# A decoder layer whose self-attention scores are computed from stacked high and low parts

## What was changed

The change holds queries and keys of self-attention as a high and a low float32r part. Both are turned once (four turns for the queries, one for the keys, no longer four), split by ScalarE and VectorE, written by DMA to DRAM scratch and read back so that the contraction dimension of 128 holds, for each of two heads, high-high, low-high, high-low and low-low rows of 16. One slot's scores are then two float32r products of 256 columns. The block-diagonal tiles and the stacked queries are doubled, and the zero half of the key tiles is written once. Projections of queries and keys move one item earlier, the columns of the projection weights are reordered on the host, and the key parts for cross-attention move to other slots. In the last cross group and the feed-forward stage some copies, subtractions and turns change their order.

```diff
-            def turn_block(b, j):
-                if j == 0:
-                    pe.wait_ge(k_rep_ready, b + 1)
-                    pe.wait_ge(q_tok_ready, b + 1)
-                if j >= 2:
-                    pe.wait_ge(qT_ready, 4 * b + j - 1)
-                    pe.wait_ge(bd_ready, 4 * b + j - 1)
-                to = bank[BLOCK_BANK[j]]
-                pe.transpose(to[:, 0:P], q_tok[:, bass.ts(j, P)], ident)
-                pe.transpose(to[:, P:2 * P], k_rep[:, bass.ts(j, P)], ident).then_inc(blkT_ready, 1)
+            def turn_queries(b):
+                pe.wait_ge(q_tok_ready, b + 1)
+                for j in range(4):
+                    mm = pe.transpose(bank[0][:, bass.ts(j, P)], q_tok[:, bass.ts(j, P)], ident)
+                mm.then_inc(qk_turned, 1)
+            def turn_keys(b):
+                pe.wait_ge(k_tok_ready, b + 1)
+                pe.transpose(bank[1][:, 0:P], k_tok[:, :], ident).then_inc(qk_turned, 1)
             def self_scores(b, g):
                 s, j = slot_of(b, g), g // 2
-                pe.wait_ge(qT_ready, 4 * b + j + 1)
-                pe.wait_ge(bd_ready, 4 * b + j + 1)
+                pe.wait_ge(q_stacked, 64 * (b + 1))
+                pe.wait_ge(k_stacked, 32 * (b + 1))
                 if counted(s - 1):
                     pe.wait_ge(masked, s - 1)
-                pe.matmul(bank[2 + g % 2][:, :], qT[:, j, :],
-                          bd[:, j, bass.ts(g % 2, NE), :], start=True, stop=True).then_inc(scores_ready, 1)
+                for i in range(2):
+                    a = 2 * (g % 2) + i
+                    mm = pe.matmul(bank[2 + g % 2][:, bass.ts(i, 2 * P)], qS[b % 2][:, 4 * a + j, :],
+                                   bd[b % 2][:, g, :, :].rearrange("p h t -> p (h t)"), start=True, stop=True,
+                                   skip_group_check=True)
+                mm.then_inc(scores_ready, 1)
...
+            def q_spill(n, l):
+                if l:
+                    sp.wait_ge(qk_l_ready, 2 * n + 1)
+                else:
+                    sp.wait_ge(qk_h_ready, 2 * n + 1)
+                    if n > 0:
+                        sp.wait_ge(q_stacked, 64 * n)
+                for hp in range(2):
+                    sp.dma_start(q_d[hp, l], (qk_l if l else qk_h)[64 * hp:64 * hp + 64, 0:4, :]
+                                 .rearrange("p j t -> p (j t)").bitcast(F32)).then_inc(q_spilled, 16)
+            def k_spill(n, l):
...
+                for r in range(2):
+                    sp.dma_start(k_d[l, r], (qk_l if l else qk_h)[:, 4, :].bitcast(F32)).then_inc(k_spilled, 16)
+            def q_stack(n):
+                sp.wait_ge(q_spilled, 64 * (n + 1))
+                if n >= 2:
+                    sp.wait_ge(scores_ready, 8 * (n - 1))
+                for hp in range(2):
+                    for r in range(2):
+                        at = 64 * hp + 32 * r
+                        sp.dma_start(qS[n % 2][at:at + 32, :, :].rearrange("p s t -> p (s t)").bitcast(F32),
+                                     q_d[hp].rearrange("l (d a) x -> (l d) (a x)", a=4)).then_inc(q_stacked, 16)
+            def k_stack(n):
+                sp.wait_ge(k_spilled, 64 * (n + 1))
+                if n < 2:
+                    sp.wait_ge(bd_cleared, 2)
+                else:
+                    sp.wait_ge(scores_ready, 8 * (n - 1))
+                for hp in range(2):
+                    sp.dma_start(bd[n % 2][64 * hp:64 * hp + 64, :, hp, :].bitcast(F32),
+                                 k_d.rearrange("l r (d g) t -> (l r d) g t", g=NG)).then_inc(k_stacked, 16)
...
+            for b in range(NB - 1):
+                if b == 0:
+                    sp.wait_ge(wqkv_l_ready, KT)
+                q_spill(b + 1, 0)
+                q_spill(b + 1, 1)
+                if b + 2 < NB:
+                    wk_load(b + 2)
+                k_spill(b + 1, 0)
+                k_spill(b + 1, 1)
+                q_stack(b + 1)
+                k_stack(b + 1)
+                if b + 3 < NB:
+                    x_load(b + 3)
...
-                    if g == 0 and not first:
-                        self_values(b - 1, 1)
+                    if g == 0:
+                        if not first:
+                            self_values(b - 1, 1)
+                        if not last:
+                            turn_queries(b + 1)
+                    if g == 1:
+                        if not last:
+                            turn_keys(b + 1)
+                        if not first:
+                            self_out(b - 1, 0, 2)
+                    if g == 2 and not first:
+                        self_out(b - 1, 2, NE)
...
+                    if b + 2 < NB:
+                        if g == 4:
+                            project_q(b + 2, 0, 1)
+                        if g == 5:
+                            project_q(b + 2, 1, KT)
+                        if g == 7:
+                            project_kv(b + 2)
                     if not last:
-                        if g == 0:
-                            project_q(b + 1, 0 if first else 2, KT)
-                        if g == 1:
-                            project_kv(b + 1)
-                        for h, k in {3: ((0, 0), (0, 1), (0, 2)), 4: ((0, 3),), 5: ((1, 0), (1, 1)),
-                                     6: ((1, 2), (1, 3))}.get(g, ()):
+                        for h, k in {2: ((0, 0),), 3: ((0, 1), (0, 2), (0, 3)), 6: ((1, 0), (1, 1), (1, 2)),
+                                     7: ((1, 3),)}.get(g, ()):
                             key_part(b + 1, h, k)
...
-            def block_diagonal(b, j):
-                dve.wait_ge(qT_ready, 4 * b + j + 1)
...
-                dve.tensor_tensor(bd[:, j, :, :], bcast(bank[BLOCK_BANK[j]][:, P:2 * P], 8, False),
-                                  bcast(bmask, P, True), ALU.mult).then_inc(bd_ready, 1)
+            def qk_rest(b, i):
...
+                dve.tensor_tensor(l, src, h.bitcast(F32), ALU.subtract).then_inc(qk_l_ready, 1)
...
+                    if b == 7:
+                        rebuild(0, 1)
+                        x2_rest(0)
+                        x2_rest(1)
                     add_before(g, b)
                     if b >= 1:
-                        moments_of(NB + b - 1, b - 1, b - 1, cross_added, s)
+                        stats_of(NB + b - 1, b - 1, b - 1, cross_added, s)
                     attended_rest(s)
+                    if b >= 1:
+                        aggregate(NB + b - 1, b - 1)
```

More of the change, by code:

```diff
@@ L46 @@
 EPS = 1e-5
-C_ID, C_MASK, C_BM, C_COS, C_SIN, C_EPS, C_POW, C_ONE = 0, 128, 256, 264, 280, 296, 297, 298
-C_ALL = 426
+C_ID, C_MASK, C_COS, C_SIN, C_EPS, C_POW, C_ONE = 0, 128, 256, 272, 288, 289, 290
+C_ALL = 418
 def counted(value):
@@ L111, in decoder_layer @@
                 wqkv_l = sb("wqkv_l", [P, KT, QKV], F32R, r1)
-                wqkv_r = sb("wqkv_r", [P, 2, QKV], F32, r1)
-                qT = sb("qT", [P, NE, P], F32, r1)
+                with ExitStack() as r6:
+                    wqkv_r = sb("wqkv_r", [P, 2, QKV], F32, r6)
+                qS1 = sb("qS1", [P, 16, P], F32R, r1)
                 v_tok = sb("v_tok", [P, 2, P], F32, r1)
@@ L164, in decoder_layer @@
                 wo_r = sb("wo_r", [P, 2, DM], F32, r3)
-                bd = sb("bd", [P, NE, 8, P], F32, r3)
+                bd1 = sb("bd1", [P, NG, 2, P], F32R, r3)
+                bd0 = sb("bd0", [P, NG, 2, P], F32R, r3)
+                qS0 = sb("qS0", [P, 16, P], F32R, r3)
+                qS, bd = (qS0, qS1), (bd0, bd1)
                 xT_r = sb("xT_r", [P, KT, P], F32, r3)
@@ L175, in decoder_layer @@
                 wk_l = sb("wk_l", [P, KT, P], F32R, r3)
+                qk_h = sb("qk_h", [P, 5, P], F32R, r3)
+                qk_l = sb("qk_l", [P, 5, P], F32R, r3)
             with ExitStack() as r3:
@@ L453, in _ @@
                     wo_load(t // 2 + 2)
+                if t == 13:
+                    q_spill(0, 0)
+                    q_spill(0, 1)
+                if t == 14:
+                    k_spill(0, 0)
+                    k_spill(0, 1)
+                    q_stack(0)
+            k_stack(0)
             sp.wait_ge(wv_l_ready, KT)
@@ L458, in _ @@
             wk_load(1)
-            for b in range(2, NB):
-                x_load(b)
-                wk_load(b)
+            x_load(2)
+            for b in range(NB - 1):
[11 more added lines that the diff above has]
+                    x_load(b + 3)
             def wq_load(g, e):
@@ L776, in _ @@
             pe.wait_ge(v_copied, 8 + 2)
+            project_q(0, 0, KT)
             project_kv(0)
-            project_q(0, 0, KT)
             value_tile(13)
+            pe.wait_ge(consts_in, 16)
+            turn_queries(0)
             value_tile(14)
-            pe.wait_ge(consts_in, 16)
-            turn_block(0, 0)
-            turn_block(0, 1)
+            turn_keys(0)
             value_tile(15)
-            turn_block(0, 2)
+            for k in range(KT):
```

(195 more changed lines are left out.)

64 lines of the change are left out of this document (25 added, 39 removed).

## The computation

```python
def _L0_attn_ref(x, w_qkv, w_o):
    qkv = x @ w_qkv                                # 512 -> 512 + 128 + 128
    # xq: 32 heads of 16; xk, xv: 8 heads of 16; rotary turn of xq and xk
    scores = jnp.einsum('bhsd,bhtd->bhst', xq, keys) * scale
    scores = jnp.where(causal, scores, -jnp.inf)
    probs = jax.nn.softmax(scores, axis=-1)
    out = jnp.einsum('bhst,bhtd->bhsd', probs, values)
    return out @ w_o
...
x = _layernorm(x + _L0_attn_ref(x, L0_attn_w_qkv, L0_attn_w_o))
x = _layernorm(x + _L0_xattn_ref(x, ctx, ctx, Wq, Wk, Wv, Wd))   # 32 heads of 128, 8 key/value heads
x = _layernorm(x + _L0_ffn_ref(x, w1, mean_w1, w2, mean_w2, w3, mean_w3))  # inner width 1792
```

## Where the time went without the edit

| what | value |
|---|---|
| time, median of 3 runs | 987.97 us (987.71 to 988.04) |
| profiled execution: its own time / its span | 986.83 us / 985.0 us |
| busy in the span | PE 950.3, DVE 659.7, ACT 556.0, POOL 516.5 us |
| L699, score product: 128 records | mean 591 ns, 65.1 us summed busy |
| L1896, mask and maximum: 512 records of one head | mean 285 ns |
| L1886, block-diagonal product: 32 records | mean 1216 ns |
| PE busy in 740 to 900 / 900 to 985 us | 155.50 / 75.94 us |

### One profiled run, no edit

One profiled execution on the slowest core, in us unless ns is written; L12 is line 12 of the kernel. 1 busy time (PEld: TensorE's weight loads), 2 busy tenths in 40 slices (PEclk: granted clock), 3 DMA queues, 4 the chain that ended last, 5 costly groups with the idle time before them and its releaser, 6 DMA issues.

```text
span 985.0 us, 15915 instructions
## 1 busy us (share of the span) xinstructions
PE 950.3 (96%) x4686; PEld 756.2 (77%) x4686; DVE 659.7 (67%) x2147; ACT 556.0 (56%) x1693; POOL 516.5 (52%) x501
## 2 busy tenths in 40 slices
PE   7999999999999999999999999999999999999996
PEld 5776666666578888888888888888777788777885
DVE  4656777667744756675747566574788988867657
ACT  4137777676854565464656556465555545545535
POOL 1025555555516656555555655554245678767513
PEclk9999999999999999999999999999999999999998
DMA  6740000000213225142422414242132233222102
GB/s 232 224 140 22 23 23 22 16 19 23 87 38 97 61 80 160 49 140 81 140 81 64 157 49 140 81 140 59 44 137 103 105 128 128 86 87 86 44 1 85
DMA packets 78259, 85.65 MB, mean 87 GB/s; under 512 B 4576, under 2 KB 55904, under 8 KB 78176
## 3 DMA queue, kind: packets, MB, share of 16 engines
q1 hardware_dynamic: 78016, 84.38, 26.5%
q10 hardware_dynamic: 160, 0.26, 0.1%
HBM read 78.34 MB, written 6.29 MB: 86 GB/s over the span
## 4 chain that ended last, share of the span: by engine, by line
PE 78%; DVE 6%; issue 6%; ACT 4%; POOL 3%; DMA 2%; SPq 0%; POOLq 0%; DVEq 0%; ACTq 0%
PE bank L564 15%; PE bank L566 14%; PE bank L565 14%; PE bank L813 5%; PE bank L872 4%; PE bank L875 4%; PE bank L874 4%; PE bank L699 3%; PE bank L1033 2%; PE bank L823 2%; PE bank L1034 2%; PE bank L1035 2%; PE bank L707 2%; PE bank L722 2%; POOL prob L1540 1%
## 5 line engine op out<-in xcount | busy, mean ns | idle before, releaser
L1540 POOL TENSOR_TENSOR prob<-prob,rinv 128x512 f32<-128x512 f32 x128 | 138.5, 1082 | 291.2 <-DVE rinv L1904 291.2
L1138 ACT ACTIVATE prob<-prob,nmax 128x128 f32<-128x128 f32 x512 | 198.6, 395 | 4.2 <-DVE nmax L1896 4.2
L1896 DVE CUSTOM_DVE_ANT_0 prob<-bank,consts 128x128 f32<-128x128 f32 x512 | 117.6, 285 | 36.9 <-issue 36.7
L564 PE MATMUL bank<-wd_h,aT_h 128*128 128x512 f32 x256 | 101.3, 396 | 5.1 <-DVE aT_l L2030 3.2
L2037 DVE TENSOR_TENSOR xs<-bank,xs 128x512 f32<-128x512 f32 x64 | 44.1, 689 | 89.7 <-PE bank L566 89.7
L566 PE MATMUL bank<-wd_h,aT_l 128*128 128x512 f32 x256 | 99.9, 390 | 0.0
L565 PE MATMUL bank<-wd_l,aT_h 128*128 128x512 f32 x256 | 99.9, 390 | 0.0
L1138 ACT ACTIVATION_READ_ACCUMULATOR prob<-prob,nmax 128x1 f32 x512 | 99.3, 194 | 0.0
L1221 ACT ACTIVATE aT_h<-bank 128x512 fp32r<-128x512 f32 x64 | 38.1, 596 | 92.4 <-PE bank L566 90.6
L2030 DVE TENSOR_TENSOR aT_l<-bank,aT_h 128x512 fp32r<-128x512 f32 x64 | 44.0, 688 | 39.0 <-ACT aT_h L1221 36.7
L813 PE MATMUL bank<-kT,qc 128*128 128x128 f32 x512 | 67.4, 275 | 0.0
(11 more groups left out here) (213 smaller groups left out, 2718.9 us busy)
## 6 DMA issues: line engine op xcount, KB each, us to landing
cw<-fw_dram SPq DMA_DIRECT2D x56, 192.0 KB, 2.8
cm<-fm_dram SPq DMA_DIRECT2D x56, 192.0 KB, 2.9
fw<-fw_dram SPq DMA_DIRECT2D x21, 512.0 KB, 3.8
fm<-fm_dram SPq DMA_DIRECT2D x21, 512.0 KB, 4.8
wd_r<-wd_dram SPq DMA_DIRECT2D x32, 256.0 KB, 4.8
wraw<-wq_dram SPq DMA_DIRECT2D x12, 512.0 KB, 4.7
v_scratch<-v_st SPq DMA_DIRECT2D x16, 256.0 KB, 3.0
v_r<-v_scratch SPq DMA_DIRECT2D x16, 256.0 KB, 3.2
```

The lines of the kernel that those rows point to most:

```text
L564: pe.matmul(out, lh, rh, start=first, stop=False)
L1138: a = act.activation(prob[:, i, e, :], prob[:, i, e, :], ACT.Exp, bias=nmax[:, i, e:e + 1], scale=-1.0, accum_out=rsum[:, i, e:e + 1])
L1540: pool.tensor_tensor(prob[:, i], prob[:, i], bcast(rinv[:, i, :], P, True), ALU.mult)\
L1896: m = dve.tensor_tensor_reduce(prob[:, i, e, :], score_bank[:, bass.ts(e, P)], cmask, -scale, 3.4e38, ALU.add, ALU.min, nmax[:, i, e:e + 1])
```

## Forecast, written ahead of the run

The prediction took TensorE to bound self-attention: 988 us before, minus 32 us there, plus 2 us for the first item, minus 1 us for reordering, gives 957 us, with 947 to 969 us holding it 8 times in 10.

## Measured

Change in run time: +1.1%.

The changed kernel takes 998.26 us (997.77 to 1000.18, 4 runs) against 987.84 us before (986.17 to 988.04): the ratio is 1.0113 with a 95% interval of 1.0095 to 1.0131, so it is 10.4 us slower. The profiled execution has a span of 996.9 us.

A forecast was written before the change was run, and what follows sets the result against it.

The forecast's parts named there:

- TensorE sets the pace of self-attention: Self-attention, about 60 to 270 us: TensorE busy 49.04 of 50 us in 150 to 200 us, other engines with slack.
- the scores cost 0.24 instead of 0.86 us and three turns go: Self-attention: 0.62 us less in each of 64 slots, 39.7 us; three fewer turns save 2.6 us per item; ceiling 42 us.
- 4 of the 5.2 us per item would come out: Self-attention items: uneven slots in the loop from scores to turned probabilities leave gaps, so 4 us per item, 32 us in all.
- about 3 us out and 3 us back: DRAM way: starts in slots 0 and 1, needed in slot 6 about 13 us later, so hidden except before the first item.
- the first item is charged 2 us: Ahead of the first self-attention item the way through DRAM is not hidden; 2 us added to the time.
- the reordering returns 1 us: Last cross group and feed-forward: the changed order should return about 1 us.
- The way to the other side: Eight small transfers per item on one queue end 6 us after slot 6: 48 us waiting against 42 saved, about 994 us; slower 0.04.

## Review

### Why the prediction was wrong

The forecast was 957 us with faster at 0.94; the kernel became 10.4 us slower. Point by point:

**That TensorE sets the pace of self-attention in the kernel before: right.** It is busy 49.04 of 50 us there, and cutting its work did shorten the item wherever nothing new held it up, from 26.8 to 23.7 us.

**That the scores cost 0.24 instead of 0.86 us and three turns go: right.** The chain of the changed kernel shows 0.24 us. PE busy fell by 21 us in spite of nine stretches at half clock.

**That 4 of the 5.2 us per item would come out: too much.** With the scores reading ready tiles, so that no item after the first waits for transport, an item took 23.7 us: 3.1 us come out. The rest went into waits for the normalised probabilities (14.5 us over the stage where the kernel before had 6.2) and for the newly summed keys, which are turned one slot after they are computed (5.8 us; 1.0 us in slot 1 of each item). So even a hidden transport would have missed the forecast: with the scores reading ready tiles the whole kernel took 974.5 us, and with the transport of items 1 to 7 left out too it took 972.7 us, 15.2 us below the kernel before, of which the reordering alone gives 8.7.

**That the way through DRAM, "about 3 us out and 3 us back", is hidden by 13 us of slack: this is the step that failed, and it is the main cause of the loss.** The slack was about right: with no waiting, the scores come 13.5 us after the first write. But the way took 15.5 to 19.4 us over items 1 to 7, 17.2 us for item 3. The 3 us were read from other transfers of 256 KB, which landed 3.0 and 3.2 us after their issue; the reads here landed after 4.5 us (queries) and 6.5 us (keys). The reads of one item are six transfers of 256 KB, 1.5 MB, on DMA engines that are all taken for 8 us at 214 GB/s, and the first of them is issued only 6.5 us after the first write, behind eight writes and a load of 256 KB. The price of one transfer was read correctly, and the number of bytes was not worked out: each query part is read back twice and each key part four times, and even the forecast's warning counted eight small transfers and not the six large ones. Leaving out two of the six reads (a third of the bytes) brought the time from 998.3 to 976.2 us; moving the load behind the reads brought it to 985.5 us; taking the wait away brought it to 974.5 us. The wait is thus shown as the cause; that it is the bytes of the reads more than their number is argued, from reads that landed sooner after their issue.

**That idle time costs only its own length: missing from the forecast.** TensorE stood still 2.3 to 4.1 us ahead of the first scores of each item but item 1 (0.9 us). Seven times its granted clock was 0.50 for 3.4 to 10.2 us afterwards; with two stretches elsewhere that makes 44 us at half clock before cross-attention. Passes of 512 columns took 0.43 us instead of 0.23. With TensorE kept at work through the wait, the clock stayed at 1.00 over 100 to 275 us and the time fell by 5.9 us to 992.4 us, in spite of the added products. The Trainium skill, "TensorE: Matmul & The Clock Gate", section "HAM oscillation — how this bites in real kernels", describes just this pattern, a wait for DMA in each turn of a loop that throttles the array again so that the next turn starts cold. The trace agrees: 0.50 in 156 to 162 us, right behind a wait of 3.5 us.

**That the first item is charged 2 us: too little.** Its first turn came at 79.1 instead of 66.3 us. Some 4 us of this are projections of item 1 that now run ahead of item 0 (twelve passes of 0.23 and twelve of 0.12 us), 4.1 us are the wait for its stacks, and 3.4 us (0.8 before) a wait for values, which the section on the hardware takes up; half-clock time comes on top.

**That the reordering returns 1 us: too little.** Alone it takes the kernel from 987.8 to 979.1 us.

**The sum as measured.** The self-attention stage ends 19.3 us later (294.9 against 275.6 us): 12.8 us at its start, 7.4 us in seven item steps (195.0 against 187.6 us), 0.9 us given back in the last item. The rest of the kernel is 7.4 us shorter (702.0 against 709.4 us). Together the span grows by 11.9 us. Of the 23.8 us that the wait for the stacks costs against a run without it, 5.9 us come back when TensorE is kept at work, and at least that share belongs to the clock.

**The way to the other side that the forecast named, transfers in order on one queue ending 6 us late with a time of 994 us, happened in kind and not in size;** a slower kernel was given 0.04. It took 48 us of waiting against 42 us saved. Measured were 23.6 us of waiting ahead of the scores and a wait worth 23.8 us in all, against a kernel without the wait that is only 13.3 us faster than before. That 994 lies near 998.3 us is luck: the one term was 24 us too large and the other 29 us.

### What to carry to other kernels

When work is moved to DMA, multiply out the bytes of one round and divide by the rate seen in the profile with all DMA engines taken, then add the order of the queue; the landing time of a lone transfer is a floor and nothing more. Here the first read was issued 6.5 us after the first write, 1.5 MB at 214 GB/s are 7.3 us, and the landing of one transfer is 3 us: 16.8 us by this estimate, where 15.5 to 19.4 were measured. Compare the result with the slack as it will be after the gain, since a faster loop leaves less room for the same transport. A wait of TensorE that comes back in each round should be priced with the stretch at half clock that can follow it, and a change made of two independent parts should be measured in parts: here one gained 8.7 us and the other lost 19 us.

### What the hardware showed unexpectedly

GpSimd clears the two key tiles at 25 to 34 us, with a subtraction whose two inputs both lie in SBUF. In the same microseconds VectorE's subtractions of 768 columns, with both inputs in SBUF, go from a median of 0.96 us (longest 1.54) to a median of 2.17 and up to 3.55 us. Kernel before, kernel after, then the clears (ns min/median/max, first and last start us):

```profile
L1989 DVE TENSOR_TENSOR wqkv_l<-wqkv_r,wqkv_h x4: 944/960/1537, 23.7 to 31.0; 128x768 fp32r<-128x768 f32 x4
```

```profile
L2092 DVE TENSOR_TENSOR wqkv_l<-wqkv_r,wqkv_h x4: 959/2168/3547, 22.9 to 30.8; 128x768 fp32r<-128x768 f32 x4
...
L1709 POOL TENSOR_TENSOR bd<-consts x2: 4310/4311/4312, 25.0 to 29.3; 128x2048 fp32r<-128x2048 f32 x2
```

The last of the four ends at 34.4 us; VectorE's copies of the value tiles follow it, TensorE waits 3.4 us for them, and a stretch of 3.4 us at half clock follows. (In the run with the load moved behind the reads, a wait of 2.9 us at this place was followed by none.) The Trainium skill, "SBUF — State Buffer", section "SBUF: two separate sides", says that a VectorE operation with two SBUF inputs and a GpSimd operation that reads SBUF exclude each other for a whole instruction. These rows agree: the last subtraction starts at 30.85 us, within the second clear (29.3 to 33.6 us), and ends 0.8 us after it, where an undisturbed one takes 0.96 us in all. No run moved the clears elsewhere, so what they cost the whole kernel is not shown.
